# A transformer layer on eight cores: the first token tile loaded first, five constant arrays packed into one load

### What does this kernel compute?

```python
x = x + attn(layernorm(x), w_qkva, gamma)
x = x + ffn(layernorm(x), W1, b1, W2, b2, Wg, bg)

def attn(x, w_qkva, gamma):
    h = x / max(norm(x), 1e-12) * sqrt(D) * gamma
    q, kv, a = split(h @ w_qkva.T, 3)
    a = sigmoid(a)
    y = scan(y_t = a_t * y_(t-1) + kv_t)      # over the tokens
    return q * y

def ffn(x, W1, b1, W2, b2, Wg, bg):           # 8 experts, hidden size 128, all of them used
    gate = softmax(x @ Wg + bg)
    h = relu(einsum('bsd,edh->bseh', x, W1) + b1)
    y = einsum('bseh,eho->bseo', h, W2) + b2
    return einsum('bse,bseo->bso', gate, y)
```

### What does the change do?

The first two token tiles are now SyncE's first loads. Identity, gate weights, gamma, gate bias and signs lie side by side in one array of 273 columns, which one load brings between the second and the third token tile; before, these were five loads, the identity's first and the other four behind the token tiles. The cast of the identity to bfloat16 moves on ScalarE from ahead of the first square root to behind the second one, and the second half of tile 1's statistics stands ahead of tile 0's transposes in the program, which changes no order on VectorE or TensorE. The four loads of b1 are issued once the last tile of the head is normalised.

```diff
--- before.py
+++ after.py
@@ -95,13 +95,9 @@
     wqd = din("wqd", [KC, 128, 3 * KC * 128])
     w1d = din("w1d", [128, E * KC * 128])
     w2d = din("w2d", [128, KC * E * 128])
-    wgd = din("wgd", [128, KC * 16])
     b2d = din("b2d", [E, D])
-    gamd = din("gamd", [128, KC])
     b1d = din("b1d", [8, E * H])
-    nmd = din("nmd", [128, 1])
-    bgd = din("bgd", [128, E])
-    idd = din("idd", [128, 128])
+    cstd = din("cstd", [128, 273])
     outd = nc.dram_tensor("outd", [NCH, 128, KC * TC], F32, kind="ExternalOutput").ap()
     gscr = nc.dram_tensor("gscr", [NCH, E, TC], BF16, kind="Internal").ap()
 
@@ -117,12 +113,14 @@
         sele = sb("sele", [128, 32], BF16)
         selw = sb("selw", [128, 128], BF16)
         ones = sb("ones", [128, 128], BF16)
-        ident = sb("ident", [128, 128], F32)
+
+        cst = sb("cst", [128, 273], F32)
+        ident = cst[:, 0:128]
+        wgf = cst[:, 128:256].rearrange("p (a b) -> p a b", b=16)
+        gam = cst[:, 256:264]
+        bgr = cst[:, 264:272]
+        nm = cst[:, 272:273]
         identb = sb("identb", [128, 128], BF16)
-        gam = sb("gam", [128, KC], F32)
-        wgf = sb("wgf", [128, KC, 16], F32)
-        nm = sb("nm", [128, 1], F32)
-        bgr = sb("bgr", [128, E], F32)
         wgs = sb("wgs", [128, E], F32)
         xb = [sb(f"xb{i}", [128, KC, TC], F32) for i in range(2)]
         xtok = sb("xtok", [128, NT, D], F32)
@@ -189,19 +187,19 @@
         ms["wgx"] = POOL.do(lambda e: e.memset(wgx[:], 0.0))
 
         ms["junk"] = DVE.do(lambda e: e.memset(grep[:, 0, :], 0.0))
-        id_t = SP.dma(lambda e: e.dma_start(out=ident[:], in_=idd), chan("d_id"))
         xt_ch = [chan(f"d_xt{i}") for i in range(NT)]
         xt_t = {0: []}
-        for i in range(NT):
-            xt_t[0].append(SP.dma(lambda e, i=i: e.dma_start(
+
+        def load_x0(i):
+            xt_t[0].append(SP.dma(lambda e: e.dma_start(
                 out=xtok[:, i, :], in_=xt[0, :, i * D:(i + 1) * D]), xt_ch[i]))
-        gam_t = SP.dma(lambda e: e.dma_start(out=gam[:], in_=gamd), chan("d_gam"))
-        wgf_t = SP.dma(lambda e: e.dma_start(out=wgf[:].rearrange("p a b -> p (a b)"), in_=wgd), chan("d_wg"))
-        bg_t = SP.dma(lambda e: e.dma_start(out=bgr[:], in_=bgd), chan("d_bg"))
-        nm_t = SP.dma(lambda e: e.dma_start(out=nm[:], in_=nmd), chan("d_nm"))
-        b1_ch = chan("d_b1")
-        for r in range(4):
-            b1_t = SP.dma(lambda e, r=r: e.dma_start(out=b1f[32 * r + 16:32 * r + 24, :], in_=b1d), b1_ch, ms["b1"])
+
+        load_x0(0)
+        load_x0(1)
+        cst_t = SP.dma(lambda e: e.dma_start(out=cst[:], in_=cstd), chan("d_cst"))
+        id_t = gam_t = wgf_t = bg_t = nm_t = cst_t
+        load_x0(2)
+        load_x0(3)
 
 
         ring = {"i": 0}
@@ -445,7 +443,6 @@
 
 
         wt = ACT.do(lambda e: e.activation(warm[:, 1:2], warm[:, 0:1], AF.Sqrt), ms["warm"])
-        ms["identb"] = ACT.do(lambda e: e.activation(identb[:], ident[:], AF.Copy), id_t)
         turn_bank = [psT, psR[0], psR[1], ps[4]]
 
         def idle_mm(n):
@@ -492,9 +489,10 @@
         head_stats(0)
         head_stats(1, (0,))
         head_norm(0)
+        head_stats(1, (1,))
+        ms["identb"] = ACT.do(lambda e: e.activation(identb[:], ident[:], AF.Copy), id_t)
         head_turn(0)
         idle_mm(3)
-        head_stats(1, (1,))
         head_stats(2, (0,))
         head_norm(1)
         head_turn(1)
@@ -522,6 +520,10 @@
         st["psT"], psR_free[0], psR_free[1], ring_free[4] = [C[0]["h"][k] for k in (2, 3, 6, 7)]
 
 
+        b1_ch = chan("d_b1")
+        SP.wait(C[0]["xn"][NT - 1])
+        for r in range(4):
+            b1_t = SP.dma(lambda e, r=r: e.dma_start(out=b1f[32 * r + 16:32 * r + 24, :], in_=b1d), b1_ch, ms["b1"])
         POOL.wait(xt_t[0][1])
         wq_t = [None] * KC
 
@@ -873,17 +875,17 @@
     nmd[:, 18] = -1.0
     nmd[:, 21] = -1.0
     nmd = nmd.reshape(128, 1)
+    cst = np.concatenate([
+        np.eye(128, dtype=np.float32), wg.reshape(128, KC * 16),
+        np.asarray(L0_attn_gamma, dtype=np.float32).reshape(KC, 128).T,
+        np.broadcast_to(np.asarray(L0_ffn_bg, dtype=np.float32), (128, E)), nmd], axis=1)
     shared = {
         "wqd": np.ascontiguousarray(wqr).reshape(KC, 128, 3 * KC * 128),
         "w1d": np.ascontiguousarray(w1).reshape(128, E * KC * 128),
         "w2d": np.ascontiguousarray(w2).reshape(128, KC * E * 128),
-        "wgd": wg.reshape(128, KC * 16),
         "b2d": np.ascontiguousarray(np.asarray(L0_ffn_b2, dtype=np.float32)),
-        "gamd": np.ascontiguousarray(np.asarray(L0_attn_gamma, dtype=np.float32).reshape(KC, 128).T),
         "b1d": b1r,
-        "nmd": nmd,
-        "bgd": np.ascontiguousarray(np.broadcast_to(np.asarray(L0_ffn_bg, dtype=np.float32), (128, E))),
-        "idd": np.eye(128, dtype=np.float32),
+        "cstd": cst,
     }
     in_maps = []
     for b in range(nb):
```

### Where does the old version spend its time?

The page is one execution under the profiler, slowest core; times in us unless marked ns, Lnnn a source line. Parts: engine busy times, 40 slices in busy tenths (PEclk is TensorE's granted clock), DMA queues, the critical chain, the costliest instruction groups (busy, mean ns, idle before and its releaser), DMA issues.

```text
span 332.4 us, 4912 instructions; the slowest of 8 cores (330.7 to 332.4 us)
## 1 busy us (share of the span) xinstructions
PE 315.9 (95%) x1570; PEld 144.0 (43%) x1601; DVE 185.1 (56%) x411; ACT 96.1 (29%) x150; POOL 59.2 (18%) x120
## 2 busy tenths in 40 slices
PE   7579999699999999999999999999999999999996
PEld 3235454354444444444444444444444444444442
DVE  0835386542778785463578774453678346643433
ACT  2471314464225421301426322203325530200000
POOL 3780003311131123000222123001131310000000
PEclk9999999979999999999999999999999999999999
DMA  6999999999940300877830200977000300155033
GB/s 147 227 165 172 228 225 183 238 183 216 199 141 0 126 4 0 119 192 260 174 145 0 98 33 1 163 195 246 32 0 1 129 0 0 51 122 211 1 121 132
DMA packets 18953, 40.53 MB, mean 122 GB/s; under 512 B 10128, under 2 KB 10416, under 8 KB 17904
## 3 DMA queue, kind: packets, MB, share of 16 engines
q1 hardware_dynamic: 15632, 25.47, 27.9%
q0 software_dynamic: 3296, 14.75, 23.3%
HBM read 40.25 MB, written 8.42 MB: 146 GB/s over the span
## 4 chain that ended last, share of the span: by engine, by line
PE 81%; DVE 7%; issue 5%; DMA 2%; ACT 2%; POOL 2%; DVEq 0%; POOLq 0%; SPq 0%; ACTq 0%
PE ps L614 42%; PE ps L683 17%; PE ps L701 16%; DVE bst L266 2%; DMA xtok<-xt 2%; PE ps L676 2%; PE ps L407 1%; DVE sc L627 1%; ACT xn L300 1%; PE ps L585 1%; PE ps L312 1%; PE ps L433 1%; PE ps L421 1%; PE ps L642 1%; DVE bb L254 0%
## 5 line engine op out<-in xcount | busy, mean ns | idle before, releaser
L614 PE MATMUL ps<-pb,wq 128*128 128x512 bf16 x750 | 169.8, 381 | 2.1 <-issue 0.6
L614 PEld LDWEIGHTS ps<-pb,wq 128*128 128x128 bf16 x768 | 74.8, 98 | 89.0 <-issue 5.4
L650 POOL TENSOR_TENSOR xb<-xb,sc 128x512 f32<-128x512 f32 x24 | 30.5, 1269 | 159.2 <-DVE sc L636 119.6
L683 PE MATMUL ps<-pb,w 128*128 128x512 bf16 x251 | 56.7, 379 | 0.3
L701 PE MATMUL ps<-h1g,w 128*128 128x512 bf16 x249 | 56.3, 379 | 0.5 <-issue 0.2
L621 ACT ACTIVATE asig<-ps 128x512 f32<-128x512 f32 x32 | 19.0, 595 | 110.2 <-PE ps L614 97.7
L627 DVE TENSOR_TENSOR_SCAN sc<-asig,carry,ps 128x512 f32<-128x512 f32 x24 | 30.7, 1279 | 33.3 <-ACT sqr L395 18.3
L704 DVE TENSOR_TENSOR xb<-ps,xb 128x512 f32<-128x512 f32 x32 | 22.1, 692 | 31.4 <-PE ps L701 31.4
L701 PEld LDWEIGHTS ps<-h1g,w 128*128 128x128 bf16 x256 | 24.4, 98 | 29.9 <-issue 1.8
L683 PEld LDWEIGHTS ps<-pb,w 128*128 128x128 bf16 x256 | 24.3, 98 | 30.1 <-issue 2.2
L686 DVE SCALAR_TENSOR_TENSOR h1g<-ps,grep 128x512 bf16<-128x512 f32 x32 | 22.1, 692 | 26.0 <-PE ps L683 25.9
(11 more groups left out here) (107 smaller groups left out, 172.1 us busy)
## 6 DMA issues: line engine op xcount, KB each, us to landing
xtok<-xt SPq DMA_DIRECT2D x12, 512.0 KB, 11.4
outd<-xb SPq DMA_DIRECT2D x12, 512.0 KB, 4.2
wq<-wqd POOLq DMA_DIRECT2D x7, 768.0 KB, 23.3
grep<-gscr SPq DMA_DIRECT2D x4, 1024.0 KB, 5.7
xb<-xd SPq DMA_DIRECT2D x8, 512.0 KB, 6.0
w<-xt POOLq DMA_DIRECT2D x4, 512.0 KB, 29.3
xb<-xd POOLq DMA_DIRECT2D x4, 512.0 KB, 46.5
w<-w1d POOLq DMA_DIRECT2D x2, 1024.0 KB, 51.4
```

The lines of the kernel that those rows point to most:

```text
L614: mm[i] = PE.do(lambda e, k=k: e.matmul(ps[banks[i]][:], wq[:, j, i, k, :], hbc[:, k, :], start=(k == 0), stop=(k == KC - 1)), h[k] if j = ...
L650: x2 = POOL.do(lambda e: e.tensor_tensor(xc[:, j, :], xc[:, j, :], sc[s][:], ALU.add), at, x_t[c][j])
L683: t = PE.do(lambda e, k=k: e.matmul(ps[b][:], w1[:, e_, k, :], xbf_of[c][:, k, :], start=False, stop=(k == KC - 1)), C[c]["xbf"][k] if e_ ...
```

### How long did it take before?

| | |
|---|---|
| time, median of 3 runs | 334.42 us (334.27 to 335.16) |
| the profiled execution: its time | 333.93 us |
| its span, slowest core (all eight) | 332.4 us (330.7 to 332.4) |
| TensorE matmuls busy | 315.9 us, 95% |
| VectorE / ScalarE / GpSimd busy | 185.1 / 96.1 / 59.2 us |
| the chain that ended last | TensorE 81%, VectorE 7%, issue 5%, DMA 2% |
| of it, the load of the token tiles | 2% |

### Faster or slower?

The change made the kernel faster by half a per cent, about two and a half times the forecast 0.65 us by the ratio of the times, twice by the medians.

The account below looks back on a forecast made before the run. The head was taken to be bound by one core's chain of waits from token tiles through VectorE and ScalarE, then TensorE; 0.46 us slot plus 0.2 us transfer, about 0.65 us, took 334.42 to 333.8 us, range 332.7 to 334.8.

Parts of the forecast that it names:

- The way named to such a gain: Head: the first tile lands over a microsecond earlier since queues start slowly, gaining more than forecast; over 0.3% faster given 0.31.
- a microsecond off the head comes off the end: Head to end: TensorE is busy nearly without a break behind the first projection, so head time saved shortens the whole.
- The issue slot: Head: the first tile's load is issued in the identity's place, at 1.06 instead of 1.52 us, 0.46 us earlier.
- the second tile gains the same: Head: the second token tile, which GpSimd's queue waits for, gains as much as the first.
- the cast of 0.29 us: Head, ScalarE: the cast to bfloat16 behind the second square root fits 0.77 us of idle time before the second normalisation.
- the identity's transfer: Head: the first tile no longer queues behind the identity's 64 KB, 0.41 us at 158 GB/s, of which 0.2 us counted.
- nothing but one core's own data sets the pace in the head: Head: the pace is set by one core's own data alone, through token tile waits, statistics and normalisation; no size given.
- the small loads and b1's rows lie on no chain: Head: the small loads and b1's rows that leave it lie on no chain; no gain counted.
- the third and fourth tile's room: Head: these tiles go behind 140 KB of constants instead of 64 KB; VectorE did not wait before, so room covers it.
- The clock, the way it was to end slower: Seam to second chunk: eight more matmuls in a slow stretch add 1.4 us, giving 335.2 us; slower given 0.09.

### Why the forecast had the direction and half of the size

**The main cause.** The kernel is faster mainly because the first token tile, now that no other load stands ahead of it, lands 1.4 us earlier, and everything up to the first projection follows it: over the eight cores VectorE's first statistics, which wait for that tile, start at a mean of 7.38 instead of 8.81 us, and the first projection at 19.25 instead of 20.62 us. With the order of the loads changed alone, nothing packed and b1 left where it was, the first statistics came at 7.27 us and the first projection at 19.38; with the constants packed and b1 late but the packed array loaded ahead of the tiles, at 8.87 and 20.67 us. So 1.24 of the head's 1.37 us are the order's.

**The number.** The forecast was 333.8 us in a range of 332.7 to 334.8 us, and 333.11 us lies in the range by its width: the forecast gain of 0.65 us was half of the measured one. The likeliest outcome by the forecast (chance 0.60) was within 0.3%; measured were 0.49%, with an interval of 0.33 to 0.64%, and a gain of over 0.3% had been given 0.31. The way named to such a gain was that the first tile lands over a microsecond earlier, because queues start slowly. The tile did land 1.43 us earlier. The reason fits less well: from 2 to 3 us the rate is 127 against 103 GB/s, slow in both kernels, and the difference comes after it, 615 against 309 KB per core from 3 to 6 us.

**That a microsecond off the head comes off the end: right.** In the profiled runs the mean span of the eight cores fell by 1.38 us, the head by 1.37 us. (What the packing took off behind the head, below, was made up in that run by two more cores that dropped in clock.)

**The issue slot, 0.46 us: right.** With the identity loaded twice ahead of the tile, the second load moved the first statistics by 0.48 us. That the second tile gains the same held too (GpSimd's queue, which waits for it, started 0.67 us earlier on the cores read), and the cast of 0.29 us fitted into ScalarE's idle time, of which 0.57 us were left behind it.

**The term that was mis-sized is the identity's transfer.** The forecast priced it by bytes, 64 KB at 158 GB/s, and took 0.2 us of it. Measured, the load ahead costs 1.43 us in all, so about 1.0 us beside its slot. And it is not mainly the bytes: a load of 0.5 KB ahead of the tile cost 1.16 us, slot included, and one of 64 KB in 32 long rows 1.34 us. A second load ahead cost about its slot. Issued from ScalarE's queue at the same moment, with the tile first in its own queue, the identity still kept the first statistics at 8.53 us. What can be seen of it is that less moves early: from 2 to 6 us 412 KB per core in the kernel before and 742 KB in the changed one, with the mean rate between 4 and 5 us at 55 and 224 GB/s. Why a load ahead slows the transfers is open. The Trainium skill, page "DMA: Bandwidth & Descriptors", section "Anatomy of one DMA — SWDGE (gpsimd) path", gives a load that GpSimd issues about 2.0 us plus its bytes at 436 GB/s. The identity, issued by SyncE, took 1.8 to 2.5 us from issue to landing, near the 2.15 us of that sum. But the sum has no term for what a load does to the one behind it: by its bytes alone the identity would have cost the tile 0.15 us, as an estimate.

**One core stood for eight.** The forecast took it that nothing but one core's own data sets the pace in the head, and read one core. The slowest cores of the two profiles, which their pages show, are 0.61 us apart at the first statistics, near the forecast; the means of all eight are 1.43 us apart, and core 2 in the one profile is 2.47 us from core 2 in the other. All cores run the same program, and yet their first statistics start at 8.24 to 9.55 us before and at 6.32 to 7.98 us after, so something beyond a core's own program sets the landing. One core looked like a confirmation that the eight do not give.

**That the small loads and b1's rows lie on no chain: wrong once the tile is early.** With b1's loads put back behind the last tile, the first projection of the changed kernel started 0.4 us later (19.67 instead of 19.27 us), VectorE waiting up to 0.92 us for the third tile, and the kernel took 333.90 instead of 333.07 us; what makes the other 0.4 us of this is open. In the kernel before that wait was covered by the late start.

**That the third and fourth tile's room covers the 140 KB of constants ahead of them** held on six of the eight cores; on the two with the earliest first tile VectorE waited 0.21 and 0.27 us for the third.

**A term that was missing: the packing itself.** On cores that did not drop to half clock behind the head the stretch from the first projection to the last matmul is 306.66 to 306.82 us with the packed array (two cores that waited for weights, 307.06 and 307.40 us, apart) and 307.04 to 307.12 us without it, whether the loads stood as before or in the new order. It stayed at 306.66 and 306.81 us with b1 put back. That is 0.3 to 0.4 us, most of it in the third chunk's projections. Which property of the packing does it, the addresses or the waits that fell away, was not tried.

**The clock, the way it was to end slower: real in size, without effect in sum.** At the seam to the second chunk, where TensorE idles before that chunk's first projections, eight matmuls took 3.58 us on a core that dropped to 1.2 GHz and 1.89 on one that did not, 1.7 us where 1.4 were forecast. But which cores drop varies from run to run in both kernels. In the timed runs 39% of the cores of the changed kernel and 24% of those of before kept the full clock throughout; a fall within the head counts there too, though it cost nothing (cores 1 and 5 of the profile before fell only there and needed 307.12 and 307.04 us from the first projection on). Behind the head it was the other way round: 21 of 32 cores dropped in the four profiles with the tile first and 29 of 56 in the seven others. Neither difference is shown to be the change's doing. The Trainium skill, page "TensorE: Matmul & The Clock Gate", section "Part 1: The HAM clock gate (the "warmup" mystery)", says of the slow matmuls at a kernel's start that their number varies from run to run of the same kernel, since the activity watch is not aligned with the kernel. The cores here show the like at the seam, where of two with the same idle pieces one dropped and one did not.

The parts, 1.4 us from the head and 0.4 us from the packing, make 1.8 us; measured were 1.6 us (0.49% of 334.4) and, in a second comparison of the same two kernels, 1.9 us (0.56%). The time of the order alone, 0.21% under before, is less than its 1.24 us in the head. Its interval, 0.07 to 0.36%, nearly reaches that, and in its profiled run two more cores than before dropped in clock; the rest of the shortfall stays open.

### What carries over to other kernels?

Try the load that the first computation waits for as the very first in any queue, ahead even of half a kilobyte, and issue nothing from another queue at the same moment; here that was worth 1.2 to 1.5 us of the head. Price what stands ahead of it by a run, not by its bytes. When the first wait shrinks, look at once at the next loads behind it: small ones that cost nothing before can hold up the third tile. With several cores, read the same row on all of them before a size is taken from it.

### What did the runs show of the hardware that was not expected?

- One load ahead of a 512 KB load, in the first microseconds of a kernel on eight cores, cost it 1.2 to 1.5 us whether it carried 0.5 KB or 64 KB, and in rows of 4, 512 or 2048 bytes; the second such load cost 0.48 us.
- The landing of the first tile differs by more than 1 us between the cores of one chip in one run: 6.32 to 7.98 us in the changed kernel, 6.38 to 8.90 us when it ran again.
- The identity took 1.8 to 2.5 us from issue to landing, by core, as the first load with the tiles issued behind it in the same queue, and 5.0 to 7.8 us from another queue when the tiles' queue started in the same moment.
